# A four-layer transformer stack: the value rows of the recurrent layer spread over SBUF by DMA instead of by 0/1 products

### Which function is being tuned?

```
out_t   = r_t @ (u * k_t v_t + S_t)      # u: "faaaa"
S_t+1   = exp(-exp(w_t)) * S_t + k_t v_t # k_t v_t: outer product in the head
```

### What does the change do?

The rep products, their two PSUM banks and the constants for them go. SyncE instead issues 16 DMAs per tile (four rounds of four), each copying the 16 rows of one d in SBUF from v to the 128 partitions of a scan buffer; v now has a spare column per sequence, so that a row is one run of 260 numbers. There are four scan buffers, one for each round. VectorE multiplies the scan buffer by k in place, and ScalarE writes the state's column after the round's DMAs. The pick products stay.

```diff
+            def spread_v(j, first=False):
+                sp.wait_ge(*taken(j, "v"))
+                for r, (c, d0) in enumerate(ROUNDS):
+                    if not first and r < len(ROUNDS) - 1:
+                        sp.wait_ge(sig["p_used"], nth(j - 1, "p_used", r + 1))
+                    elif not first:
+                        sp.wait_ge(*full(j - 1, "att"))
+                    for d in range(RD):
+                        rows_of_d = vT[d0 + d::S0, c].rearrange("h b t -> h (b t)")
+                        sp.dma_start(scan[r][:, d].rearrange("p b t -> p (b t)"),
+                                     rows_of_d[:, None, :].to_broadcast([P // S0, S0, NB * SEG]))\
+                            .then_inc(v_spread[r], 16)
...
                 next_mask1(i)
+                spread_v(i + 1)
                 next_x(i + 1)
...
# GpSimd, set-up
-            for h in range(P // S0):
...
-            for d in range(S0):
-                step(pool.tensor_scalar(rep[:, d], head8[:], rowsel[:, d:d + 1], None, ALU.mult))
+            step(pool.memset(vT[:], 0.0))
...
# ScalarE, y_proj and y_rep
-                    whole(j, ("v",), vT[:])
+                    whole(j, ("v",), vT[:, :, :, 1:], src=bank("v")[:].rearrange("p (c b t) -> p c b t", c=C, b=NB))
...
-                    act.wait_ge(*full(j, "x5", "g"))
-                if r >= 2:
-                    act.wait_ge(sig["p_used"], nth(j, "p_used", r - 1))
-                act.activation(scan[r % 2][:, :, :, 0], s0[:, c, :, d0:d0 + RD].rearrange("p b d -> p d b"), ACT.Copy)\
+                act.wait_ge(v_spread[r], (j + 1) * 16 * RD)
+                act.activation(scan[r][:, :, :, 0], s0[:, c, :, d0:d0 + RD].rearrange("p b d -> p d b"), ACT.Copy)\
                    .then_inc(sig["state_row"], 1)
...
# TensorE
-            def y_rep(j, r):
...
-                        ins = pe.matmul(bank("vrep", r, k)[:, e * T:(e + 1) * T], rep[:, d0 + k * DD + e], vT[:, c],
-                                        start=True, stop=True)
...
# VectorE, y_rep
-                    dve.wait_ge(*full(j, "vrep", r, k))
-                    dve.tensor_tensor(scan[r % 2][:, k * DD:(k + 1) * DD, :, 1:],
-                                      bank("vrep", r, k)[:].rearrange("p (d b t) -> p d b t", d=DD, b=NB),
-                                      by_seq(kT[:, c])[:, None].to_broadcast([P, DD, NB, L]), ALU.mult)\
-                       .then_inc(drains("vrep", r, k), 1)
+                    kv = scan[r][:, k * DD:(k + 1) * DD, :, 1:]
+                    dve.tensor_tensor(kv, kv, by_seq(kT[:, c])[:, None].to_broadcast([P, DD, NB, L]), ALU.mult)\
+                       .then_inc(sig["expanded"], 1)
```

More of the change, by code:

```diff
@@ L66 @@
 NORMS = {"x": 4, "y": 2}
-CONSTS_BUILT = 63
+CONSTS_BUILT = 40
 FIXED = {"y_bonus": VRING[0], "x_half1": SRING[0], "x_half2": SRING[0], "x_half3": SRING[0]}
@@ L154, in psum_plan @@
         elif kind == "y_rep":
-            for k in range(RD // DD):
-                take("vrep", int(part), k, bank=VRING[k % len(VRING)])
+            pass
         elif kind == "y_col":
@@ L175 @@
     "gate_tanh": 1, "state_row": len(ROUNDS), "scanned": len(ROUNDS) * SCANS, "p": len(ROUNDS) * SCANS,
-    "p_used": len(ROUNDS) - 1, "ruk": C, "square": 1, "rstd_att": 1, "affine_att": 1, "gated": 1, "ffn_mix": 2 * C,
+    "p_used": len(ROUNDS) - 1, "expanded": len(ROUNDS) * SCANS, "ruk": C, "square": 1, "rstd_att": 1, "affine_att": 1, "gated": 1, "ffn_mix": 2 * C,
     "x2": 1, "kk_squared": 1, "resid": 5, "mask_rows": 1,
@@ L199, in build @@
         mean8 = sb("mean8", [P, P])
-        rep = sb("rep", [P, S0, P])
         pick = sb("pick", [P, S0, P])
-        rowsel = sb("rowsel", [P, S0])
         kv8 = sb("kv8", [64, KVH])
@@ L283, in build @@
         x5 = {"w": x5_w, "k": x5_k, "v": x5_v, "r": mix, "g": x5_w}
-        kT, vT, rT, gT = (sb(n, [P, C, T]) for n in ("kT", "vT", "rT", "gT"))
+        kT, rT, gT = (sb(n, [P, C, T]) for n in ("kT", "rT", "gT"))
+        vT = sb("vT", [P, C, NB, SEG])
         decay = sb("decay", [P, C, DD, NB, SEG])
-        scan = [sb(f"scan{k}", [P, RD, NB, SEG]) for k in range(2)]
+        scan = [sb(f"scan{k}", [P, RD, NB, SEG]) for k in range(len(ROUNDS))]
         t1, t1g = (scan[0][:, k].rearrange("p b t -> p (b t)")[:, 0:T] for k in range(2))
@@ L292, in build @@
         bonv = sx
-        rr_tok = vT[:, :, :].rearrange("p c t -> p (c t)").rearrange("p (n e) -> p n e", e=E)
+        rr_tok = vT[:, :, :, :].rearrange("p c b t -> p (c b t)")[:, 0:NP * E].rearrange("p (n e) -> p n e", e=E)
         kkT = kT
@@ L337, in build @@
         stored = sem("stored")
+        v_spread = [sem(f"v_spread{r}") for r in range(len(ROUNDS))]
         filled = [sem(f"filled{b}") for b in range(8)]
@@ L559, in _ @@
             next_rows(0)
+            spread_v(0, first=True)
             next_x(0)
@@ L568, in _ @@
             next_mask1(NT - 2)
+            spread_v(NT - 1)
             store(NT - 2)
@@ L644, in y_p @@
                     pool.wait_ge(sig["scanned"], nth(j, "scanned", r * SCANS + k + 1))
-                    v = scan[r % 2][:, k * DD:(k + 1) * DD, :, 0:L]
+                    v = scan[r][:, k * DD:(k + 1) * DD, :, 0:L]
                     pool.tensor_tensor(v, v, by_seq(rT[:, c])[:, None].to_broadcast([P, DD, NB, L]), ALU.mult)\
@@ L1083, in y_bonus @@
                 by_head(j, "bon", head8, ruk)
-            def y_rep(j, r):
[L1087 to L1091, removed]
-                        ins = pe.matmul(bank("vrep", r, k)[:, e * T:(e + 1) * T], rep[:, d0 + k * DD + e], vT[:, c],
-                                        start=True, stop=True)
-                    ins.then_inc(fills("vrep", r, k), 1)
             def y_col(j, r):
@@ L1103, in y_col @@
                         pe.wait_ge(sig["p"], nth(j, "p", r * SCANS + d // DD + 1))
-                    ins = pe.matmul(bank("att")[:, chunk_cols(c)], pick[:, d0 + d], scan[r % 2][:, d, :, 0:L],
+                    ins = pe.matmul(bank("att")[:, chunk_cols(c)], pick[:, d0 + d], scan[r][:, d, :, 0:L],
                                     start=d0 + d == 0, stop=d0 + d == S0 - 1)
@@ L1411, in x_m2 @@
                 mlp_product(j, "m2", m2_w, "m1")
-            run(pe, {"y_turn": y_turn, "y_maa": y_maa, "y_x5": y_x5, "y_proj": y_proj, "y_bonus": y_bonus, "y_rep": y_rep,
+            run(pe, {"y_turn": y_turn, "y_maa": y_maa, "y_x5": y_x5, "y_proj": y_proj, "y_bonus": y_bonus,
                      "y_col": y_col, "y_mean": y_mean, "y_var": y_var, "y_wo": y_wo, "y_turn2": y_turn2, "y_rk": y_rk,
@@ L1523, in y_bonus @@
                 dve.wait_ge(*full(j, "bon"))
-                dve.tensor_tensor(bonv[:], by_chunk(bank("bon")[:]), vT[:], ALU.mult).then_inc(drains("bon"), 1)
+                dve.tensor_tensor(seqs(bonv), bank("bon")[:].rearrange("p (c b t) -> p c b t", c=C, b=NB), vT[:, :, :, 1:],
+                                  ALU.mult).then_inc(drains("bon"), 1)
             def y_rep(j, r):
@@ L1531, in y_rep @@
                 for k in range(SCANS):
-                    dve.wait_ge(*full(j, "vrep", r, k))
-                    dve.tensor_tensor(scan[r % 2][:, k * DD:(k + 1) * DD, :, 1:],
-                                      bank("vrep", r, k)[:].rearrange("p (d b t) -> p d b t", d=DD, b=NB),
-                                      by_seq(kT[:, c])[:, None].to_broadcast([P, DD, NB, L]), ALU.mult)\
-                       .then_inc(drains("vrep", r, k), 1)
+                    kv = scan[r][:, k * DD:(k + 1) * DD, :, 1:]
+                    dve.tensor_tensor(kv, kv, by_seq(kT[:, c])[:, None].to_broadcast([P, DD, NB, L]), ALU.mult)\
+                       .then_inc(sig["expanded"], 1)
                 for k in range(SCANS):
-                    dve.wait_ge(*taken(j, "vrep", r, k))
-                    line = scan[r % 2][:, k * DD:(k + 1) * DD].rearrange("p d b t -> p (d b t)")
+                    dve.wait_ge(sig["expanded"], nth(j, "expanded", r * SCANS + k + 1))
+                    line = scan[r][:, k * DD:(k + 1) * DD].rearrange("p d b t -> p (d b t)")
                     dve.tensor_tensor_scan(line, decay[:, c].rearrange("p d b t -> p (d b t)"), line, 0.0, ALU.mult, ALU.add)\
@@ L1688 @@
     from concourse.bass_utils import run_bass_kernel_spmd
-    nc = bacc.Bacc("TRN2", target_bir_lowering=False, num_devices=1)
+    nc = bacc.Bacc("TRN2", target_bir_lowering=False, num_devices=1, dynamic_dma_scratch_size=1024)
     arrays, handles = {}, {}
```

### Where does the old version spend its time?

One profiled execution on the slowest core, in us unless ns is written; L12 is line 12 of the kernel. 1 busy time (PEld: TensorE's weight loads), 2 busy tenths in 40 slices (PEclk: granted clock), 3 DMA queues, 4 the chain that ended last, 5 costly groups with the idle time before them and its releaser, 6 DMA issues.

```text
span 2698.2 us, 44296 instructions
## 1 busy us (share of the span) xinstructions
PE 2402.1 (89%) x15363; PEld 1656.6 (61%) x15363; DVE 1345.8 (50%) x2579; ACT 1191.0 (44%) x2428; POOL 837.5 (31%) x659
## 2 busy tenths in 40 slices
PE   4698998989989899998999989898998999989878
PEld 3466665665667566675666657666675666657645
DVE  1564454546545464454645545464454645545443
ACT  2244544435444444444444444444444444444343
POOL 4242241323313332142422423233132422423222
PEclk8899999999999999999999999999999999999999
DMA  6000000000000000000000000000000000000000
GB/s 172 13 5 5 17 5 17 1 5 17 5 17 1 13 9 5 17 5 13 5 5 17 5 17 1 13 9 5 17 5 13 5 5 17 5 17 1 5 1 5
DMA packets 82349, 34.75 MB, mean 13 GB/s; under 512 B 61668, under 2 KB 81416, under 8 KB 82184
## 3 DMA queue, kind: packets, MB, share of 16 engines
q1 hardware_dynamic: 80564, 30.85, 4.5%
q10 hardware_dynamic: 1620, 1.27, 0.2%
HBM read 27.91 MB, written 4.19 MB: 12 GB/s over the span
## 4 chain that ended last, share of the span: by engine, by line
PE 48%; issue 27%; DVE 17%; ACT 4%; POOL 4%; DVEq 0%; POOLq 0%; ACTq 0%
PE bank L1001 18%; PE bank L1339 5%; DVE mx L1601 4%; PE bank L1260 3%; PE bank L1054 3%; DVE scan L1540 3%; PE bank L1222 3%; DVE probs L1605 3%; PE bank L1149 2%; PE bank L1372 2%; PE bank L1104 2%; DVE scan L1533 2%; PE bank L1282 2%; POOL b_tok L631 1%; DVE sx L1480 1%
## 5 line engine op out<-in xcount | busy, mean ns | idle before, releaser
L671 POOL TENSOR_TENSOR arena<-arena,head 128x512 f32<-128x512 f32 (+1 forms) x224 | 351.9, 1597 | 666.3 <-ACT arena L746 372.2
L867 ACT ACTIVATE probs<-probs 128x512 f32<-128x512 f32 x320 | 201.4, 629 | 358.4 <-DVE probs L1605 358.4
L1601 DVE TENSOR_REDUCE mx<-bank 128x8 f32<-128x512 f32 (+1 forms) x320 | 219.3, 685 | 135.3 <-PE bank L1222 81.5
L1149 PEld LDWEIGHTS bank<-ident,probs 128*128 128x128 f32 x1280 | 144.4, 141 | 196.2 <-issue 103.1
L746 ACT ACTIVATE probsT<-bank 128x512 f32<-128x512 f32 x320 | 189.0, 591 | 166.7 <-PE bank L1149 165.5
L1605 DVE TENSOR_TENSOR probs<-bank,mx 128x512 f32<-128x512 f32 x320 | 221.2, 691 | 19.1
L1592 DVE TENSOR_TENSOR b_tok<-bank,b_tok 128x512 f32<-128x512 f32 x64 | 44.2, 691 | 372.6 <-PE bank L1339 278.1
L1149 PE MATMUL bank<-ident,probs 128*128 128x128 f32 x1280 | 203.5, 282 | 24.0 <-DVE o_tok L1620 23.9
L646 POOL TENSOR_TENSOR scan<-scan,rT 128x512 f32<-128x512 f32 x128 | 188.9, 1495 | 111.3 <-DVE scan L1540 111.3
L1260 PE MATMUL bank<-arena,qT 128*64 128x512 f32 x768 | 207.1, 618 | 0.0
L1540 DVE TENSOR_TENSOR_SCAN scan<-decay,scan 128x520 f32<-128x520 f32 x128 | 183.7, 1474 | 0.0
(11 more groups left out here) (224 smaller groups left out, 4542.1 us busy)
## 6 DMA issues: line engine op xcount, KB each, us to landing
Kaug<-in_mask_Bx1xSxS_ff SPq DMA_DIRECT2D x64, 128.0 KB, 2.7
x_tok<-in_x SPq DMA_DIRECT2D x16, 256.0 KB, 2.7
ctx_tok<-in_ctx SPq DMA_DIRECT2D x16, 256.0 KB, 2.7
out<-b_tok SPq DMA_DIRECT2D x16, 256.0 KB, 2.2
m_w<-in_L_xattn_mlp_w SPq DMA_DIRECT2D x2, 1024.0 KB
fc_w<-in_L_xattn_fc_w SPq DMA_DIRECT2D x1, 1024.0 KB
proj_w<-in_L_xattn_proj_w SPq DMA_DIRECT2D x1, 1024.0 KB
crow<-in_ctx SPq DMA_DIRECT2D x32, 4.0 KB
```

Source lines behind the costliest of these rows:

```text
L671: pool.tensor_tensor(dst, src[:, None, :].to_broadcast([P, CH, n_keys]), head16[:, :, None].to_broadcast([P, CH, n_keys]), ALU.mult)\
L867: act.activation(slot, slot, ACT.Exp).then_inc(sig[f"exp{layer}"], 1)
L1149: ins = pe.transpose(bank("T", layer, n)[:, m * P:(m + 1) * P], probs[n % 3][:, m * P:(m + 1) * P], ident[:])
L1601: dve.tensor_reduce(top, scores, AX, ALU.max).then_inc(sig["vector_step_x"], own_x.one())
```

### How fast was the old version?

| what | value |
|---|---|
| median of 3 runs | 2706.7 us (2704.94 to 2715.6) |
| the profiled execution: its time, its span | 2700.05 us, 2698.2 us |
| busy: PE, DVE, ACT, POOL | 2402.1, 1345.8, 1191.0, 837.5 us |
| v times rep on PE (L1092), 512 records | 122.9 us |
| the engine that waited for L1092: DVE L1533, 2 times | 8.9 us |
| DVE idle before the product L1533, of it for ACT L830 | 122.5, 113.4 us |
| set-up on POOL: rowsel (L607, L609), rep (L611) | 4.29, 5.47 us |
| set-up: POOL's last constant (L623) releases PE's first product at | 26.86 us |
| 128 KB load Kaug, issue to landing | 2.7 us |
| 256 KB load x_tok: issue on SyncE; issue to landing | 0.37; 2.7 us |

### What happened to the run time?

New time over old: 1.0164, so slower.

The changed kernel takes 2758.15 us (median of 4 runs, 2731.77 to 2783.98) against 2706.75 us. The longest of these runs, over 1.5% above the shortest, counts as slow and stays out of the ratio, which over the other three, with a median of 2748.65 us and so 41.9 us above before, is 1.0164, with a 95% interval of 1.013 to 1.0198 (the quotient of these medians is 1.0155). It is slower, and its runs lie further apart than those before (2704.94 to 2715.6). The profiled execution is the longest of them, 2783.98 us with a span of 2782.1 us, so its tiles are longer than those of the median run, and the clock of single tiles is known for this run alone. The granted clock of the other three was 0.956 (2731.77 us), 0.948 (2748.65 us) and 0.938 (2767.65 us), and here 0.930; before it was 0.978.

A forecast was written before the change was run, and what follows sets the result against it. The prediction took VectorE to set the pace where the change acts; -5 (TensorE), -9 (set-up), +8 (copies) and +44 (product from SBUF) gave +38 us, so 2745 us, between 2695 and 2785.

The forecast's parts named there:

- VectorE, not TensorE, sets the pace where the change acts: In a tile, the chain of waits stays mostly on VectorE's products, scans and score work until the second attention ends.
- The product is caught 2.7 times of 8 in a tile by 1.03 us, 2.8 us each tile, +44 us: VectorE's product, with both operands in SBUF, is held up beside GpSimd's work: +44 us in 16 tiles.
- The set-up, -9 us: On the path before the tiles, the 5.47 us rep loop and rowsel's 4.29 us go, a small memset comes: -9 us.
- The copies come half a microsecond late, +8 us: After v is written, the first copies end near 1313.4, against 1312.9 for the state column: +8 us.
- TensorE's 122.9 us are nearly all hidden; 5 us of them count as gain: VectorE waited for TensorE's rep products only twice, 8.9 us together, so removing their 122.9 us counts as -5 us.

### Why was the prediction right, and where a step missed?

The forecast was 2745 us, and the time is 2758.15 (2748.65 for the three runs that give the ratio 1.0164). **The main cause is VectorE's product.** It now takes both operands from SBUF and is held up by GpSimd's work beside it, on the path that sets the pace. With that operand back in PSUM and everything else of the change kept (copies, waits, TensorE's products put back), the kernel took 2713.6 us, with the products put back but the operand in SBUF 2740.4 us: 27 us for the operand's place (31 by the ratios to before, 1.0131 and 1.0018). With GpSimd's work of the stretch cut away, the 128 products took 82.8 us instead of 125.8 and none over 740 ns (maximum 1753 with that work), so GpSimd is what holds them up. The Trainium skill, "SBUF — State Buffer", "SBUF: two separate sides", says that a VectorE instruction with two SBUF inputs and a GpSimd instruction that reads SBUF take turns on a shared pair of ports, and that the one that comes second waits. The traces agree: the product from SBUF ran to 1756 ns, the one from PSUM to 692 at most before the change.

The steps of the sum, one by one (v is the value tile that each tile's products start from):

- *VectorE, not TensorE, sets the pace where the change acts.* Right. VectorE's busy share in the 20 us that start 10 us after v is written is 9.0 of 10 us before and 9.1 after, and the last scan of a tile moved from 29.4 to 32.2 us after v.
- *The product is caught 2.7 times of 8 in a tile by 1.03 us, 2.8 us each tile, +44 us.* The mechanism was right, and the product itself lost what was said: 125.7 - 82.5 = 43.2 us. That the size came out is in part luck: four of the eight were caught, in two rounds and not three, by 0.68 us each on average. And it is not all net. The scans, which ran to 2334 ns before (1474 on average), stayed at or below 1237: 183.7 us became 151.2. The product of r and k behind them took 38.3 us instead of 15.4. With the operand back in PSUM they took 175.5 and 15.4, so both belong to the operand's place. VectorE's busy time rose by 32.3 us, and the time by 27. The term was mis-sized: 44 us forecast, 27 measured (31 by the ratios; tiles at full clock lose 2.2 to 2.5 us each, 35 to 40 in sixteen).
- *The set-up, -9 us.* Right at its own place: the constants release TensorE's first product at 17.45 us instead of 26.86, -9.4 us. Not all of it is kept: v of the second tile is written at 164.50 us instead of 166.97 in the changed kernel, and at 163.10 and 161.31 in the two with the products put back, so 2.5 to 5.7 us are left there.
- *The copies come half a microsecond late, +8 us.* The first product starts 4.89 us after v instead of 4.13, 0.76 us later; an issue held SyncE's queue for 0.64 us where 0.4 was reckoned. In tiles at full clock, copies with the operand in PSUM cost 0.0 to 0.7 us each, so the term fits. The kernel with copies and PSUM operand is 5.7 us above before (2713.62 against 2707.93), although the set-up gives 9.4 back at its place; the 15 us that copies and all that is left are worth by subtraction thus hold more than the copies. No run took the copies away alone.
- *TensorE's 122.9 us are nearly all hidden; 5 us of them count as gain.* This step failed, and in its sign where it was tested alone. The products were hidden, but they also kept TensorE busy. With the products cut short in the kernel before, so that nothing but TensorE's work was removed, it took 2721.7 us against 2707.9 (ratio 1.0056, 1.0033 to 1.0079): 14 us lost where 5 were to be gained. In that trace the granted clock fell to 0.60 to 0.83 in the 10 to 20 us after v in seven of fifteen tiles, while before it was 1.00 in all; tiles at full clock throughout took 161.2 to 161.5 us, the others up to 169.3. In the changed kernel TensorE was 6.2 instead of 10.0 us busy in those 10 us, and the clock fell there to 0.60 to 0.74 in all fifteen tiles of the one run that was profiled. The Trainium skill, "TensorE: Matmul & The Clock Gate", "Part 1: The HAM clock gate", puts it as "activity releases the throttle"; the traces here agree with that sentence (clock 1.00 with 10.0 of 10 us busy before, 0.67 with 6.2 in a tile after).

  What the fall costs in the changed kernel is open. With the products put back unread it took 2740.4 us, 8 us less than 2748.65, and 9 by the two ratios to before, 1.0164 and 1.0131, whose intervals overlap (1.013 to 1.0198 and 1.0083 to 1.0179); the shortest runs of the two are equal (2731.77 us at a clock of 0.956, 2730.34 at 0.977). Nor did the fall right after v lengthen its tiles: the last scan ends 32.2 us after v with the clock at 0.60 to 0.74 as well as, with the products put back, at 1.00, and the longest tile, 172.1 us, had a higher clock in the 20 us that start 10 us after v (0.83) than the shortest, 165.5 us (0.66). Its clock was lower behind them, 0.94 against 0.99; what lowered it there no run shows.

As differences of medians the parts are -9 for the set-up, +15 for the copies and the rest, +27 for the operand's place and +8 for taking TensorE's products away, +41 us in all; by the ratios they are -9, +14, +31 and +9, together about +44. They add up to the whole by construction, since each is the step from one kernel to the next and the 15 is a remainder, so the sum proves none of them. The forecast's +38 us came near partly by luck: an operand term that was too large (44 us) stood beside a TensorE term of the wrong sign (-5).

### What carries over to other kernels?

Before moving an operand of a VectorE product from PSUM to SBUF, look at what GpSimd does beside it in the timeline: there a product of 0.68 us may become one of 1.7, and if VectorE sets the pace, that is the price. Work that is hidden on TensorE is not always free to remove: with that work alone cut short the kernel took 14 us longer here. Read the granted clock tile by tile, and see whether the tiles where it fell are the long ones: a fall in a stretch where another engine sets the pace need not cost anything. Judge a slowed engine by its whole path, since relief and loss move between neighbours (here 43 us lost in the product and 32 us won in the scans).

### What was not expected of the hardware?

- Taking TensorE work away lowered the granted clock and cost time with nothing else changed: 0.956 to 0.968 in the kernel with the short products, 0.971 to 0.979 before, +14 us. In the same kernel the same stretch ran at 1.00 in some tiles and 0.60 to 0.83 in others.
- The runs of the changed kernel order themselves by the granted clock: 0.956, 0.948, 0.938, 0.930 for 2731.77, 2748.65, 2767.65, 2783.98 us. But a lower mean clock is not a longer time by itself: with the products put back a run at 0.977 took 2730.34 us.
- 16 copies of 130 KB within SBUF, each writing every row it reads to eight partitions, landed 2.5 us (median) after issue, but the 16 issues held SyncE's queue for 10.29 us, 0.64 us each.
